# Freeing the output banks from VectorE instead of ScalarE at the end of an attention chunk

**Profile.** One profiled execution on the slowest core, in us unless ns is written; L12 is line 12 of the kernel. 1 busy time (PEld: TensorE's weight loads), 2 busy tenths in 40 slices (PEclk: granted clock), 3 DMA queues, 4 the chain that ended last, 5 costly groups with the idle time before them and its releaser, 6 DMA issues. The chain is left out here.

```text
span 4218.2 us, 84221 instructions
## 1 busy us (share of the span) xinstructions
PE 3788.9 (90%) x33931; PEld 2487.4 (59%) x33931; DVE 3436.4 (81%) x4806; ACT 3200.8 (76%) x5294; POOL 69.3 (2%) x47
## 2 busy tenths in 40 slices
PE   5689999999999979999999976799999999999776
PEld 2346666666666746666666662366666666666655
DVE  6559999999999758888888836599999999998465
ACT  5578988988888558887777846688888988887322
POOL 0000000000000000000000000000000000000011
PEclk8799999999999989999999998999999999999888
DMA  4853323232232100000000018733323233231200
GB/s 134 246 124 48 46 38 52 38 48 43 41 48 35 18 21 1 1 2 1 1 1 1 1 37 238 193 37 48 43 40 49 39 46 42 40 50 18 57 1 11
DMA packets 555716, 208.52 MB, mean 49 GB/s; under 512 B 470832, under 2 KB 528304, under 8 KB 553280
## 3 DMA queue, kind: packets, MB, share of 16 engines
q1 hardware_dynamic: 555328, 203.13, 26.9%
HBM read 114.72 MB, written 88.08 MB: 48 GB/s over the span
## 5 line engine op out<-in xcount | busy, mean ns | idle before, releaser
L1019 DVE TENSOR_TENSOR prob<-prob 128x1024 f16<-128x1024 f32 x1024 | 1348.2, 1365 | 148.6 <-ACT prob L916 144.2
L910 ACT ACTIVATE fold<-psum 128x512 f16<-128x512 f32 x2048 | 1194.1, 613 | 187.1 <-PE psum L777 176.4
L808 PE MATMUL psum<-vpack,prob 128*128 128x129 f16 x8192 | 1139.5, 221 | 49.1 <-DVE prob L1019 42.6
L810 PE MATMUL psum<-vpack,prob 128*128 128x129 f16 x8192 | 1135.4, 220 | 0.0
L916 ACT ACTIVATE prob<-psum 128x1024 f32<-128x1024 f32 x1024 | 1049.4, 1030 | 27.3 <-PE psum L791 27.3
L808 PEld LDWEIGHTS psum<-vpack,prob 128*128 128x128 bf16 x8192 | 798.2, 98 | 237.9 <-DVE prob L1019 118.2
L810 PEld LDWEIGHTS psum<-vpack,prob 128*128 128x128 f16 x8192 | 803.3, 98 | 205.8 <-issue 2.1
L777 PE MATMUL psum<-qkv 128*128 128x512 f16 x2048 | 780.9, 384 | 78.5 <-ACT fold L910 42.5
L790 PE MATMUL psum<-qkv 128*128 128x512 f16 x2048 | 777.6, 380 | 5.3 <-ACT prob L916 3.0
L791 PE MATMUL psum<-qkv 65*128 65x512 f16 x2048 | 782.2, 382 | 0.0
L1005 DVE TENSOR_TENSOR fold<-fold 128x2048 f16<-128x2048 f16 (+2 forms) x768 | 599.1, 780 | 119.8 <-ACT fold L910 102.3
(11 more groups left out here) (220 smaller groups left out, 4323.4 us busy)
## 6 DMA issues: line engine op xcount, KB each, us to landing
qkv<-qk_dram SPq DMA_DIRECT2D x108, 256.0 KB, 4.8
qkv<-qk_dram SPq DMA_DIRECT2D x336, 64.0 KB, 4.2
pv_dram<-arena SPq DMA_DIRECT2D x32, 512.0 KB, 5.0
qk_dram<-prob SPq DMA_DIRECT2D x32, 512.0 KB, 6.8
v_dram<-arena SPq DMA_DIRECT2D x16, 1024.0 KB, 5.1
vpack<-v_dram SPq DMA_DIRECT2D x256, 64.0 KB, 4.1
o_dram<-o_now SPq DMA_DIRECT2D x128, 128.0 KB, 2.5
arena<-o_dram SPq DMA_DIRECT2D x128, 128.0 KB
```

The source lines that it names most:

```text
L808: pe.matmul(o_ps[:, b, 0:2 * D + 1], p_hi(i)[:, cols], v, start=kt == 0 and b % 2 == 0, stop=False, skip_group_check=True)
L810: mm = pe.matmul(o_ps[:, b, 0:2 * D + 1], p_lo(i)[:, cols], v, start=False, stop=kt == NT - 1, skip_group_check=True)
L910: act.activation(fold[:, gr % 2, i % 2, kc * QC:(kc + 1) * QC], banks0[p % 3] if first(n) else work[p % 2], ACT.Copy, scale=1.0 / MAX_UNIT ...
L1019: dve.tensor_tensor(p_lo(i), prob[:, i % PB, :], p_hi(i), ALU.subtract).then_inc(sem["lo_done"], 1)
```

**Old kernel.**

- time, median of 3 runs: 4219.97 us (4214.68 to 4223.48)
- the profiled execution, time: 4219.96 us
- the profiled execution, span: 4218.2 us
- PE (TensorE) busy: 3788.9 us, 90%
- DVE (VectorE) busy: 3436.4 us, 81%
- ACT (ScalarE) busy: 3200.8 us, 76%
- mean granted TensorE clock: 0.965

**Computes.**

```python
scores = jnp.einsum('bhid,bhjd->bhij', q * scale, k)
probs = jax.nn.softmax(scores, axis=-1)
attn = jnp.einsum('bhij,bhjd->bihd', probs, v)
```

**Patch.** ScalarE's copy takes only the 64 columns of the low part of each of the four outputs of a chunk. VectorE adds the high part and takes the reciprocals straight from the output banks. TensorE's wait ahead of a chunk's first values matmul, on the semaphore of the copy, becomes a wait on VectorE's sum and reciprocal of the chunk before. The causal layer keeps its own code.

```diff
# TensorE, values()
                         if kk == 0 and (i == 0 or steps[i - 1][0] != c):
-                            pe.wait_ge(sem["o_copied"], past["o_copied"] + OC_CREDIT + n * NCH + c)
+                            if not (first(n) and c == 0):
+                                pe.wait_ge(sem["o_summed"], past["o_summed"] + 2 * (n * NCH + c))
...
# ScalarE, copy_out()
-                        act.activation(o_sb[:, c % 2, :, 0:2 * D + 1], o_ps[:, :, 0:2 * D + 1], ACT.Copy).then_inc(sem["o_copied"], 1)
+                        act.activation(o_sb[:, c % 2, :, D:2 * D], o_ps[:, :, D:2 * D], ACT.Copy).then_inc(sem["o_low"], 1)
...
# VectorE, normalise()
-                        dve.wait_ge(sem["o_copied"], past["o_copied"] + OC_CREDIT + m + 1)
+                        dve.wait_ge(sem["o_low"], past["o_low"] + m + 1)
                         dve.wait_ge(sem["o_done"], past["o_done"] + OD_CREDIT + m)
                         o = o_sb[:, c % 2]
-                        dve.tensor_tensor(o[:, :, 0:D], o[:, :, 0:D], o[:, :, D:2 * D], ALU.add).then_inc(sem["o_summed"], 1)
-                        dve.reciprocal(o_rec[:, :], o[:, :, 2 * D]).then_inc(sem["o_summed"], 1)
+                        dve.tensor_tensor(o[:, :, 0:D], o_ps[:, :, 0:D], o[:, :, D:2 * D], ALU.add).then_inc(sem["o_summed"], 1)
+                        dve.reciprocal(o_rec[:, :], o_ps[:, :, 2 * D]).then_inc(sem["o_summed"], 1)
```

More of the change, by code:

```diff
@@ L134, in build @@
             "row0", "row1", "row2", "row3",
-            "consts_set", "scores_ready", "exp_done", "lo_done", "pv_done", "o_copied", "o_summed", "o_done",
+            "consts_set", "scores_ready", "exp_done", "lo_done", "pv_done", "o_copied", "o_low", "o_summed", "o_done",
             "v_packed", "gate_ready", "gate_kept", "top_step", "gate_tanh", "pv_split", "mix_split",
@@ L931, in head0 @@
                     def head0():
-                        act.sem_inc(sem["o_copied"], OC_CREDIT)
                         def copies_of(gr):
@@ L1092, in switch_attention @@
                                 ("scores_ready", H * ST), ("exp_done", H * ST), ("lo_done", H * ST), ("pv_done", PV_CREDIT + H * ST),
-                                ("o_copied", OC_CREDIT + H * NCH), ("o_summed", 2 * H * NCH), ("o_done", OD_CREDIT + H * NCH),
+                                ("o_low", H * NCH), ("o_summed", 2 * H * NCH), ("o_done", OD_CREDIT + H * NCH),
                                 ("gate_ready", 2 * NT), ("gate_kept", 2 * NT), ("gate_tanh", GATE_PARTS), ("top_step", 1 + GATE_PARTS * TOPS),
```

**Predicted.** TensorE was taken to set the pace in the two non-causal layers. Stalls of 96 x 2.3 + 32 x 4.6 = 368 us, less 55 us recovered, gave +313 us: 4530 us, range 4435 to 4620 us.

**After the run.** Change in run time: +7.8%.

The changed kernel takes 4548.67 us (median of 3 runs, 4545.97 to 4549.67), against 4219.97 us before: 1.0783 times the time, 95% interval 1.0762 to 1.0805, or 328.7 us more.

What follows compares the result with a forecast made beforehand.

Steps and rivals of the forecast that it cites:

- the waiting: TensorE at chunk ends of the two non-causal layers: 368 us of stalls less 55 us recovered, leaving +313 us.
- The stall inside a head: At 96 chunk ends inside heads, TensorE waits about 2.3 us for VectorE's reciprocal, queued behind a low part.
- The stall at a head's end: At 32 chunk ends, TensorE waits about 4.6 us, as the next head's maxima also precede VectorE's reciprocal.
- Old waits given back: TensorE's earlier idle time in both layers, at most about 90 us: 55 us recovered as VectorE and ScalarE catch up.
- VectorE's reading of PSUM: At a chunk's end, VectorE reading the output banks from PSUM may cost 0.1 us.
- ScalarE's shorter copy: Copying 256 instead of 516 elements at chunk ends gives back about 0.2 us; 128 x 0.2 us called off the path.
- The other side: VectorE reaches the reciprocal before TensorE asks, leaving only ScalarE's saving of 128 x 0.2 us: some 4194 us; chance of faster 0.03.

**Why the prediction held, and where its sum was off.**

The prediction said that the change would slow the kernel from 4220 to 4530 us, because TensorE would have to wait at each chunk end for VectorE's reciprocal, which stands behind a low part of the probabilities in VectorE's queue. It took 4548.67 us, and that wait is the reason. The mechanism was right; the sum lacked a term for the clock and counted the waiting too high, and that the two nearly cancelled was luck.

The main cause of the outcome is the moved wait. With TensorE's wait alone moved to VectorE's sum and reciprocal, and the copy and VectorE's reads left as before, the kernel took 4545.69 us, as long as with the whole change. With the whole change and only VectorE's queue reordered, so that sum and reciprocal come ahead of the low part, it took 4289.95 us. With the last maxima of the next head moved behind them as well, it took 4164.35 us, 1.3% under the kernel before.

Point by point:

- The stall inside a head was put at 2.3 us, read from where TensorE's next chunk and the reciprocal stood in the old trace, less the shorter copy. It was 2.09 us. Right in kind, a little large.
- The stall at a head's end was put at 4.6 us, with the maxima in front. It was 4.45 us. Right; but there are 30 such ends with a chunk behind them, not 32. Both stalls together are 334 us where the prediction had 368.
- Old waits given back were put at 55 us. It was about 80 us: while TensorE stands, VectorE and ScalarE get ahead, and TensorE's waits on low parts (42.6 us) and on ScalarE's copies of the pieces (42.5 us) nearly vanish. With smaller waits it was 86 us: in the two layers TensorE's idle time outside the new stalls fell from 91.8 to 5.6 us, so nearly all that could come back did.
- The step that failed is the clock, which had no term in the sum. TensorE's granted clock, 1.00 in the stretch read before, had a mean of 0.96 after: it fell to 0.50 at all 30 stalls at heads' ends and at 32 of the 96 inside heads, and mostly stayed there for some 3.4 us, nearly all of it full work. With the stalls filled with matmuls whose result nothing reads the clock stayed at 1.00 and the kernel took 4452.57 us, 96 us less. The Trainium skill, in "TensorE: Matmul & The Clock Gate", Part 1 (The HAM clock gate), says that the clock goes to half when the engine has been idle; the trace agrees, with 0.50 behind a stall of 4.4 us.
- That the total came out near was luck, as the errors were of opposite sign: the waiting was put at 313 us, and 233 us were left of the loss with the stalls filled; the 96 us of the clock, which the sum lacked, made up for it. By the single terms the loss would be 334 - 86 + 96 = 344 us, against 329 measured; where the 15 us between them went stays open. TensorE's busy time in the two layers rose by 81.6 us, not 96.
- That VectorE's reading of PSUM might cost 0.1 us a chunk was not borne out: the sum took 410 ns from PSUM and 416 ns from SBUF (medians), the reciprocal 170 against 178 ns (means). The Trainium skill, in "VectorE: DVE Perf Modes", § The perf-mode tier table, gives a tensor-tensor operation in fp32 the same rate from either memory; the trace agrees.
- ScalarE's shorter copy, 0.38 instead of 0.595 us, lies on the path inside a head, at the head of the chain. The prediction took 0.2 us off the stall for it and yet called that saving off the path. It shortened the waits inside heads by 20.2 us in all (200.7 against 220.9 us with the long copy), and those at heads' ends, where VectorE is busy with the maxima, not at all (133.6 against 133.5 us). The total didn't show it, since with the longer stall more of the low clock fell into idle time.
- The other side, VectorE reaching the reciprocal before TensorE asks, was priced at 4194 us and given little chance. In VectorE's old order it did not happen; once sum, reciprocal and product stood ahead of the low part and of the last maxima in its queue, it nearly did, with waits of 0.44 us inside a head and 0.23 us at its end.

**What to carry to other kernels.**

When a buffer's release moves from one engine to another, what counts is not how long the releasing instruction takes but what stands ahead of it in that engine's queue: here 0.6 us of sum and reciprocal came some 2.1 us after the copy inside a head, behind a low part and the exponential that it needs, and behind 4.5 us of VectorE's other work at a head's end. Read it from the old trace, by laying the new releaser's end beside the waiter's start; then reorder the queue before giving up the idea. Add a term for the clock when TensorE is to stand still regularly, and test it by filling the gaps with matmuls that nobody reads.

**What the runs showed of the hardware.**

A stall of 2 to 4.5 us on TensorE costs more than its length: in the changed kernel the clock fell to 0.50, mostly for some 3.4 us, at each of the 30 stalls of 4.45 us and at 32 of the 96 of 2.09 us, and filling the stalls gave 96 us back. With VectorE's queue reordered, the 96 stalls of 0.44 us had no such fall. Where the low clock falls matters as much as how long it lasts: with stalls 0.2 us longer, part of it lay inside the stalls, and the time was no longer (4545.69 against 4548.67 us).
